# A quantised feed-forward on one core: the rounded activations as packed int8, their guards on GpSimd

## The chip, the cores and the metric

One core of one Trainium2 chip runs the whole kernel in one launch. The metric is the device time of that core in microseconds, the median of 3 runs. The operands come from device memory and the result goes back there.

## The reference, cut to what matters

```python
# x: (128, 32, 256) f32; cond: (128,) int; cond_w: (200, 32, 32); w1: (1024, 256); w2: (256, 1024)
def act_quant(x):                       # one scale for each row
    scale = 127.0 / clip(max(abs(x), axis=-1, keepdims=True), 1e-5)
    return clip(round(x * scale), -128, 127) / scale
def weight_quant(w):                    # one scale for each weight
    scale = 1.0 / clip(mean(abs(w)), 1e-5)
    return clip(round(w * scale), -1, 1) / scale
y   = einsum('bct,bcd->bdt', x, cond_w[cond])
h   = gelu(act_quant(y) @ weight_quant(w1).T)         # tanh form
out = x + act_quant(h) @ weight_quant(w2).T
```

All rounded values are small integers, so the kernel multiplies integers held as bf16 and puts the scales back afterwards.

## The kernel before

The 128 samples of 32 rows are 4096 rows of 256 numbers. A tile is 128 rows (four samples), so there are 32 tiles, numbered `s`; two tiles are a pair (16 pairs), four are a quad. Instructions are placed by hand on five queues, one for each engine, with counted semaphores between them; each queue runs strictly in its own order, and the middle of the kernel is a loop over quads on each.

What is done for a pair: TensorE multiplies x by a block-diagonal matrix of the gathered condition weights (`mix_pair`, into `y_ps`, one buffer). VectorE takes the largest magnitudes (`pair_max`), from them a step and its reciprocal (`pair_step`, `pair_inv`) and the scale for the next product (`pair_h_scale`). ScalarE rounds y (`round_pair`, into `y_mag`); TensorE turns it (`turn_pair`, four 128x128 transposes); VectorE copies it out of PSUM (`copy_pair`).

What is done for a tile: TensorE multiplies by the first weight (`up`, four matmuls of 512 columns into one of two `h_ps`); ScalarE applies gelu (`gelu`, into `g`, a ring of four); VectorE takes the row maximum (`tile_max`), then three operations on 128x1 (`tile_step`: guard against zero and the factor 1/127; `tile_o_scale`: the scale of the output; `tile_inv`: the reciprocal). GpSimd rounds the tile (`round_tile`, L307) by one multiply and an add of a large constant, after which the low half of each f32, seen as f16, is 1536 plus the integer. TensorE turns these halves in eight transposes (`turn`, L383, the one buffer `gt_ps`), reading every other f16. ScalarE copies them out (`copy_turned`, L729), subtracting 1536. TensorE multiplies by the second weight (`down`, L399, eight matmuls of 256 columns into the one `o_ps`), and VectorE scales and adds x (`result`, L561).

The orders that matter. TensorE's step for tile s: `up(s)`, `down(s-4)`, in every second step `turn_pair` of one pair and `mix_pair` of the next, then `turn(s-2)`. ScalarE's step: `gelu(s)`, in every second step `round_pair`, then `copy_turned(s-2)`. VectorE has a plain step (`result(s-4)`, `tile_max`, the three small operations) and a step that also serves a pair:

```python
def stage1_step(i, k, pair, n):
    result(s - 4, k); tile_max(s, k); copy_pair(pair - 1, 1 - n); pair_max(pair, n)
    tile_step(s, k); pair_step(pair, n); tile_o_scale(s, k)
    pair_inv(pair, n); pair_h_scale(1 - n); tile_inv(s, k)
```

Ahead of the loop the weights are scaled, rounded (the second one on GpSimd, L298), clipped (VectorE, L587) and turned. Behind it the last pair is turned, four tiles are finished without a new pair, and the last tile is rounded and copied by VectorE itself (L696, L701).

Of the kernel before, what the change touches and what calls it, by code (L numbers as in the profile page):

```python
# [32 lines left out]
U32 = mybir.dt.uint32  # L33
ALU = mybir.AluOpType
# [10 lines left out]
def adaln_ffn(nc: bass.Bass, x: bass.AP, cond: bass.AP, cond_w: bass.AP,  # L45
# [19 lines left out]
    with ExitStack() as ctx:  # L65
# [50 lines left out]
        g_mag = sb("g_mag", [P, RING, H], F32)  # L116
        g_max = sb("g_max", [P, RING], F32)
        g_step = sb("g_step", [P, RING], F32)
# [47 lines left out]
        g_mag_ready = sem("g_mag_ready")  # L166
# [3 lines left out]
        g_max_done, g_step_done, o_scale_done = sem("g_max_done"), sem("g_step_done"), sem("o_scale_done")  # L170
# [5 lines left out]
        def halves(ap):  # L176

            return ap.bitcast(F16).rearrange("p (n two) -> p n two", two=2)[:, :, 0]

# [86 lines left out]
        def _(pool):  # L266
# [37 lines left out]
            pool.reg_mov(scaled, 1)  # L304

            def round_tile(k):
                nc.gpsimd.tensor_scalar(g_mag[:, k, :], g[:, k, :], g_inv[:, k:k + 1], MAGIC,  # L307
                                        ALU.mult, ALU.add).then_inc(g_mag_ready, 1)

            with pool.Fori(0, QUADS - 1):  # L310
                for k in range(QUAD):
                    pool.wait_ge(g_inv_ready, scaled)
                    pool.reg_add(scaled, scaled, 1)
                    round_tile(k)
            for k in range(QUAD - 1):
                pool.wait_ge(g_inv_ready, TILES - QUAD + k + 1)
                round_tile(k)


        @block.tensor  # L320
        def _(pe):
# [46 lines left out]
            def turn(s, k):  # L368

                if isinstance(s, int) and s == TILES - 1:  # L370
                    pe.wait_ge(last_rounded, 1)
                else:
                    pe.wait_ge(g_mag_ready, s + 1)
# [8 lines left out]
                for c in range(HK):  # L382
                    ins = nc.tensor.transpose(turned[:, c * P:(c + 1) * P],  # L383
                                              halves(g_mag[:, k, c * P:(c + 1) * P]), ident[:, :])
                ins.then_inc(gt_ps_ready, 1)

            def down(s, k):
# [10 lines left out]
                for c in range(HK):  # L398
                    ins = nc.tensor.matmul(sums[:, 0:D], g_t[:, k, c * P:(c + 1) * P], w2_t[:, c, :],  # L399
# [64 lines left out]
            for n, bank in enumerate((gt_ps[:, :], o_ps[:, :].bitcast(F16))):  # L464
                for k in range(per_bank):
                    for c in range(DK):
                        at = c * H + (n * per_bank + k) * P
                        ins = nc.tensor.transpose(bank[:, k * D + c * P:k * D + (c + 1) * P],
                                                  halves(w2_mag[:, at:at + P]), ident[:, :])
# [25 lines left out]
        def _(dve):  # L495
# [41 lines left out]
            def tile_step(s, k):  # L537
                dve.wait_ge(g_max_done, s + 1)
                nc.vector.tensor_scalar(g_step[:, k:k + 1], g_max[:, k:k + 1], EPS, INV_QMAX,  # L539
                                        ALU.max, ALU.mult).then_inc(g_step_done, 1)  # L540

            def tile_o_scale(s, k):
                nc.vector.tensor_scalar(o_scale_of(s, k), g_max[:, k:k + 1], EPS, w2_unit[:, :],  # L543
                                        ALU.max, ALU.mult).then_inc(o_scale_done, 1)

            def tile_inv(s, k):
                dve.wait_ge(g_step_done, s + 1)
                nc.vector.reciprocal(g_inv[:, k:k + 1], g_step[:, k:k + 1]).then_inc(g_inv_ready, 1)  # L548
# [40 lines left out]
            def step(i, k):  # L589
# [4 lines left out]
                tile_scales(s, k)  # L594

            def stage1_step(i, k, pair, n):
# [71 lines left out]
            tile_scales(0, 0)  # L668
# [9 lines left out]
            tile_scales(1, 1)  # L678
# [10 lines left out]
            for k in range(QUAD - 1):  # L689
# [4 lines left out]
            tile_scales(last, k)  # L694
# [114 lines left out]
```

## Time and profile before

| | us |
|---|---|
| median of 3 runs (lowest, highest) | 114.73 (113.61, 114.93) |
| span of the profiled execution, first to last instruction | 112.0 |
| TensorE matmul busy | 100.5 (90%) |
| VectorE busy | 97.5 (87%) |
| ScalarE busy | 83.7 (75%) |
| GpSimd busy | 49.0 (44%) |

The profile is one execution. Its span leaves out what lies ahead of the first and behind the last instruction; for this execution only the span is given, and the median of the runs lies 2.7 us above it. TensorE's granted clock is 1.000 over the whole span. "PEld" in the rows is TensorE's weight load, which runs beside its matmuls; a matmul's row is longer than the distance to the next one, since they overlap.

### The profile page before, as it was taken

How to read it: one execution, taken by the hardware profiler on the slowest of the kernel's cores; microseconds unless marked ns; L12 is line 12 of the kernel's file. 1: busy time of each engine (PE TensorE's matmuls, PEld its weight loads, DVE VectorE, ACT ScalarE, POOL GpSimd, SP SyncE). 2: the span in 40 equal slices, each digit the busy share in tenths (PEclk: the TensorE clock that was granted, in tenths of full speed). 3: DMA queues.
4: the chain of work that ended last, by engine and by line, in shares of the span. 5: the costliest groups of instructions: out<-in, count | busy, mean ns of one | idle time of the engine just before them, and what ended most of it. 6: DMA issues, size and time to landing. Idle time of an engine off the chain costs nothing.

```text
span 112.0 us, 2778 instructions
## 1 busy us (share of the span) xinstructions
PE 100.5 (90%) x824; PEld 71.6 (64%) x824; DVE 97.5 (87%) x277; ACT 83.7 (75%) x113; POOL 49.0 (44%) x55
## 2 busy tenths in 40 slices
PE   0878994678999999999999999999999997999990
PEld 0423761346776777777777777787868685767860
DVE  5369789999889999898989898989898989999781
ACT  4028579188898897979797888888797979799810
POOL 6568767244524352616171717171616162534300
PEclk9999999999999999999999999999999999999999
DMA  1998355764402631353135305430202020202025
GB/s 22 310 285 284 85 186 187 212 185 110 111 0 83 200 100 19 107 180 101 20 104 177 105 12 120 161 105 12 94 0 94 0 94 0 94 6 97 0 94 187
DMA packets 14427, 12.15 MB, mean 108 GB/s; under 512 B 4308, under 2 KB 13652, under 8 KB 14420
## 3 DMA queue, kind: packets, MB, share of 16 engines
q1 hardware_dynamic: 14020, 11.41, 33.4%
q0 software_dynamic: 400, 0.66, 2.0%
q8 instruction: 3, 0.05, 0.2%
q14 instruction: 4, 0.03, 0.1%
HBM read 7.34 MB, written 4.72 MB: 108 GB/s over the span
## 4 chain that ended last, share of the span: by engine, by line
PE 71%; DVE 11%; issue 5%; DMA 4%; ACT 4%; POOL 1%; SPq 1%; ACTq 0%; POOLq 0%
PE o_ps L399 20%; PE h_ps L362 20%; PE y_ps L351 12%; PE gt_ps L383 12%; DMA w_in<-in_w 4%; DVE g_max L530 3%; PE yt_ps L329 3%; PE h_ps L399 2%; DVE y_max L506 1%; PE h_ps L422 1%; DVE mix L582 1%; ACT g L722 1%; POOL g_mag L307 1%; DVE w_mag L587 1%; PE h_ps L445 1%
## 5 line engine op out<-in xcount | busy, mean ns | idle before, releaser
L307 POOL TENSOR_SCALAR g_mag<-g,g_inv 128x1024 f32<-128x1024 f32 x31 | 35.5, 1145 | 50.1 <-DVE g_inv L548 50.1
L530 DVE TENSOR_REDUCE g_max<-g 128x1 f32<-128x1024 f32 x32 | 38.8, 1212 | 2.7 <-ACT g L722 2.5
L722 ACT ACTIVATE g<-h_ps,h_scale 128x1024 f32<-128x1024 f32 x32 | 35.8, 1120 | 3.0 <-PE h_ps L362 3.0
L729 ACT ACTIVATE g_t<-gt_ps 128x1024 bf16<-128x1024 f16 x30 | 30.8, 1027 | 9.5 <-PE gt_ps L383 9.5
L362 PE MATMUL h_ps<-w_t,y_t 128*128 128x512 bf16 x128 | 32.7, 379 | 0.8 <-DVE y_t L525 0.8
L399 PE MATMUL o_ps<-w_t,g_t 128*128 128x256 bf16 x224 | 29.0, 273 | 0.1
L399 PEld LDWEIGHTS o_ps<-w_t,g_t 128*128 128x128 bf16 x224 | 21.8, 98 | 8.8 <-issue 0.5
L383 PE MATMUL gt_ps<-ident,g_mag 128*128 128x128 f16 x248 | 18.9, 219 | 0.8 <-POOL g_mag L307 0.4
L383 PEld LDWEIGHTS gt_ps<-ident,g_mag 128*128 128x128 f16 x248 | 16.2, 98 | 4.1 <-POOL g_mag L307 0.8
L351 PE MATMUL y_ps<-x_all,mix 128*128 (+1 forms) x64 | 17.9, 403 | 0.4 <-ACT mix L743 0.4
L362 PEld LDWEIGHTS h_ps<-w_t,y_t 128*128 128x128 bf16 x128 | 11.2, 98 | 9.0 <-DVE y_t L525 1.2
L561 DVE SCALAR_TENSOR_TENSOR x_all<-o_ps,o_scale,x_all 128x256 f32 (+1 forms) x28 | 13.4, 479 | 2.8 <-PE o_ps L399 2.0
L713 ACT ACTIVATE y_mag<-y_ps,y_inv 128x256 f32<-128x256 f32 x32 | 13.4, 473 | 1.4 <-DVE y_inv L516 1.4
L351 PEld LDWEIGHTS y_ps<-x_all,mix 128*128 128x128 f32 x64 | 11.2, 196 | 2.5 <-issue 1.4
L506 DVE TENSOR_REDUCE y_max<-y_ps 128x2 f32<-128x512 f32 x16 | 10.9, 681 | 1.0 <-PE y_ps L351 1.0
L287 POOL DMA_INDIRECT mix_rows<-in_cond_w,row_of x8 | 8.5, 1064 | 3.4 <-issue 2.1
L329 PE MATMUL yt_ps<-ident,y_mag 128*128 128x128 f16 x64 | 6.2, 220 | 2.3 <-ACT y_mag L713 2.2
L329 PEld LDWEIGHTS yt_ps<-ident,y_mag 128*128 128x128 f16 x64 | 4.6, 98 | 3.8 <-ACT y_mag L713 3.6
L422 PE MATMUL h_ps<-zeros 128*128 128x512 bf16 x18 | 6.9, 545 | 0.0
L525 DVE TENSOR_SCALAR y_t<-yt_ps 128x512 bf16<-128x512 f16 x16 | 6.6, 415 | 0.0
L543 DVE TENSOR_SCALAR o_scale<-g_max,w_unit 128x1 f32<-128x1 f32 x32 | 6.5, 204 | 0.0
L539 DVE TENSOR_SCALAR g_step<-g_max 128x1 f32<-128x1 f32 x32 | 4.8, 149 | 0.6
(67 smaller groups left out, 64.8 us busy)
## 6 DMA issues: line engine op xcount, KB each, us to landing
out<-x_all SPq DMA_DIRECT2D x15, 256.0 KB, 2.2
x_all<-in_x SPq DMA_DIRECT2D x7, 512.0 KB
w_in<-in_w SPq DMA_DIRECT2D x2, 512.0 KB, 4.4
w_in<-in_w SPq DMA_DIRECT2D x4, 256.0 KB, 3.0
x_all<-in_x SPq DMA_DIRECT2D x2, 256.0 KB, 5.2
mix_dram<-mix_samples SPq DMA_DIRECT2D x1, 512.0 KB, 3.1
mix<-mix_dram SPq DMA_DIRECT2D x24, 16.0 KB, 1.8
out<-x_all SPq DMA_DIRECT2D x2, 128.0 KB, 1.9
```

The lines of the kernel that those rows point to most:

```text
L307: nc.gpsimd.tensor_scalar(g_mag[:, k, :], g[:, k, :], g_inv[:, k:k + 1], MAGIC, ALU.mult, ALU.add).then_inc(g_mag_ready, 1)
L329: ins = nc.tensor.transpose(yt_ps[:, (e * DK + c) * P:(e * DK + c + 1) * P], halves(y_mag[:, n, e * D + c * P:e * D + (c + 1) * P]), ident ...
L351: ins = nc.tensor.matmul(y_ps[:, e * D:(e + 1) * D], diag[:, k * P:(k + 1) * P], x_all[:, bass.ds((2 * pair + e) * D, D)], start=True, sto ...
L362: ins = nc.tensor.matmul(h_ps[k % 2][:, n * HALF:(n + 1) * HALF], y_t[:, k // 2, (k % 2) * D + c * P:(k % 2) * D + (c + 1) * P], w1_t[:, c ...
L383: ins = nc.tensor.transpose(turned[:, c * P:(c + 1) * P], halves(g_mag[:, k, c * P:(c + 1) * P]), ident[:, :])
L399: ins = nc.tensor.matmul(sums[:, 0:D], g_t[:, k, c * P:(c + 1) * P], w2_t[:, c, :], start=(c == 0), stop=(c == HK - 1))
L506: nc.vector.tensor_reduce(y_max[:, 2 * n:2 * n + 2], y_ps[:, :].rearrange("p (e t) -> p e t", e=2), AX.X, ALU.max, apply_absolute_value=Tr ...
L530: nc.vector.tensor_reduce(g_max[:, k:k + 1], g[:, k, :], AX.X, ALU.max, apply_absolute_value=True).then_inc(g_max_done, 1)
L561: nc.vector.scalar_tensor_tensor(row, sums[:, 0:D], o_scale_of(s, k), row, ALU.mult, ALU.add).then_inc(result_ready, 1)
L713: ins = nc.scalar.activation(y_mag[:, n, e * D:(e + 1) * D], y_ps[:, e * D:(e + 1) * D], ACT.Copy, scale=y_inv[:, 2 * n + e:2 * n + e + 1] ...
L722: nc.scalar.activation(g[:, k, :], h_ps[k % 2][:, :], ACT.Gelu_apprx_tanh, scale=h_scale[:, k:k + 1]).then_inc(g_ready, 1)
L729: nc.scalar.activation(g_t[:, k, :], turned[:, :], ACT.Copy, bias=-HALF_OFFSET).then_inc(g_t_ready, 1)
```

## The change

GpSimd now writes the rounded tile as int8 (`g_int`), by a multiply alone. Two neighbouring int8 are one f16 pattern, so four transposes of 128x128 f16 move the 1024 columns, and the copies out of PSUM read int8 and subtract nothing. After the turn the even and the odd columns of a stretch of 256 lie interleaved; `down` reads its stationary operand with a step of two elements, and the second weight is turned in the matching order. VectorE keeps the maximum and a reciprocal of the unguarded maximum; the guard, the factor 127 and the output's scale are two 128x1 operations on GpSimd ahead of the rounding. The pair's operations in `stage1_step` stand in another order.

```diff
+        def every_other(row, c, part):
+            return row.rearrange("p (c n two) -> p c n two", c=HK // 2, two=2)[:, c, :, part]
...
+            def o_scale_tile(k, place=None):
+                at = k if place is None else place
+                nc.gpsimd.tensor_scalar(o_scale[:, at:at + 1], g_max[:, k:k + 1], EPS, w2_unit[:, :],
+                                        ALU.max, ALU.mult).then_inc(o_scale_done, 1)
+            def guard_tile(k):
+                nc.gpsimd.tensor_scalar(g_inv[:, k:k + 1], g_rec[:, k:k + 1], 1.0 / EPS, QMAX,
+                                        ALU.min, ALU.mult).then_inc(g_inv_ready, 1)
             def round_tile(k):
-                nc.gpsimd.tensor_scalar(g_mag[:, k, :], g[:, k, :], g_inv[:, k:k + 1], MAGIC,
-                                        ALU.mult, ALU.add).then_inc(g_mag_ready, 1)
+                nc.gpsimd.tensor_scalar(g_int[:, k, :], g[:, k, :], g_inv[:, k:k + 1], 1.0,
+                                        ALU.mult, ALU.mult).then_inc(g_int_ready, 1)
...
-                    pool.wait_ge(g_inv_ready, scaled)
+                    pool.wait_ge(g_rec_done, scaled)
                     pool.reg_add(scaled, scaled, 1)
+                    guard_tile(k)
+                    o_scale_tile(k)
+                    pool.wait_ge(g_inv_ready, guarded)
+                    pool.reg_add(guarded, guarded, 1)
                     round_tile(k)
...
-                for c in range(HK):
+                pairs = g_int[:, k, :].bitcast(F16)
+                for c in range(HK // 2):
                     ins = nc.tensor.transpose(turned[:, c * P:(c + 1) * P],
-                                              halves(g_mag[:, k, c * P:(c + 1) * P]), ident[:, :])
+                                              pairs[:, c * P:(c + 1) * P], ident[:, :])
...
-                    ins = nc.tensor.matmul(sums[:, 0:D], g_t[:, k, c * P:(c + 1) * P], w2_t[:, c, :],
+                    ins = nc.tensor.matmul(sums[:, 0:D], every_other(g_t[:, k, :], c // 2, c % 2), w2_t[:, c, :],
...
-            def tile_scales(s, k):
-                tile_step(s, k)
-                tile_o_scale(s, k)
-                tile_inv(s, k)
+            def tile_rec(s, k):
+                dve.wait_ge(g_max_done, s + 1)
+                nc.vector.reciprocal(g_rec[:, k:k + 1], g_max[:, k:k + 1]).then_inc(g_rec_done, 1)
...
-                tile_step(s, k)
+                tile_rec(s, k)
                 pair_step(pair, n)
-                tile_o_scale(s, k)
+                pair_h_scale(1 - n)
                 pair_inv(pair, n)
-                pair_h_scale(1 - n)
-                tile_inv(s, k)
...
-            nc.vector.tensor_scalar(g_mag[:, k, :], g[:, k, :], g_inv[:, k:k + 1], MAGIC,
-                                    ALU.mult, ALU.add).then_inc(last_rounded, 1)
+            nc.vector.tensor_scalar(g_int[:, k, :], g[:, k, :], g_inv[:, k:k + 1], 1.0,
+                                    ALU.mult, ALU.mult).then_inc(last_rounded, 1)
...
-            nc.vector.tensor_scalar(g_t[:, k, :], gt_ps[:, :], -HALF_OFFSET, None, ALU.add).then_inc(last_turned, 1)
+            nc.vector.tensor_copy(g_t[:, k, :], gt_ps[:, 0:H // 2].bitcast(I8)).then_inc(last_turned, 1)
...
-                nc.scalar.activation(g_t[:, k, :], turned[:, :], ACT.Copy, bias=-HALF_OFFSET).then_inc(g_t_ready, 1)
+                nc.scalar.activation(g_t[:, k, :], turned[:, 0:H // 2].bitcast(I8), ACT.Copy).then_inc(g_t_ready, 1)
```

## Rows read from the trace of the kernel before

**Rows 1.** The page's first part: busy us, share of the span, instructions of each engine.
```profile
PE 100.5 (90%) x824; PEld 71.6 (64%) x824; DVE 97.5 (87%) x277; ACT 83.7 (75%) x113; POOL 49.0 (44%) x55
```

**Rows 2.** The chain that ended last, one pair: start us, us, what.
```profile
61.48 0.86 PE h_ps L362 x4
...
64.36 0.45 PE gt_ps L383 x8
...
66.99 0.86 PE h_ps L362 x4
```

**Rows 3.** Timeline, ScalarE's rounding of y: start, us, engine, operation, count [idle before].
```profile
28.55 0.84 ACT L713 ACTIVATE y_mag<-y_ps,y_inv 128x256 f32<-128x256 f32 x2 [0.86 <-DVE y_inv L516]
33.99 0.84 ACT L713 ACTIVATE y_mag<-y_ps,y_inv 128x256 f32<-128x256 f32 x2 [0.38 <-DVE y_inv L516]
39.37 0.84 ACT L713 ACTIVATE y_mag<-y_ps,y_inv 128x256 f32<-128x256 f32 x2
...
50.23 0.84 ACT L713 ACTIVATE y_mag<-y_ps,y_inv 128x256 f32<-128x256 f32 x2
...
94.31 0.84 ACT L713 ACTIVATE y_mag<-y_ps,y_inv 128x256 f32<-128x256 f32 x2
```

**Rows 4.** Timeline of one turn from reciprocal to reciprocal of y.
```profile
33.72 0.17 DVE L516 RECIPROCAL y_inv<-y_step 128x2 f32<-128x2 f32 x1
...
34.72 1.02 ACT L729 ACTIVATE g_t<-gt_ps 128x1024 bf16<-128x1024 f16 x1
...
35.63 1.12 ACT L722 ACTIVATE g<-h_ps,h_scale 128x1024 f32<-128x1024 f32 x1
...
36.78 1.22 DVE L530 TENSOR_REDUCE g_max<-g 128x1 f32<-128x1024 f32 x1 [0.19 <-ACT g L722]
...
38.25 0.68 DVE L506 TENSOR_REDUCE y_max<-y_ps 128x2 f32<-128x512 f32 x1
...
39.17 0.17 DVE L516 RECIPROCAL y_inv<-y_step 128x2 f32<-128x2 f32 x1
```

**Rows 5.** Groups by line and form: operation, count, busy us, mean ns, idle before.
```profile
L307 POOL TENSOR_SCALAR g_mag<-g,g_inv 128x1024 f32<-128x1024 f32 x31 | 35.5, 1145 | 50.1 <-DVE g_inv L548 50.1
...
L399 PEld LDWEIGHTS o_ps<-w_t,g_t 128*128 128x128 bf16 x224 | 21.8, 98 | 8.8 <-issue 0.5
...
L383 PEld LDWEIGHTS gt_ps<-ident,g_mag 128*128 128x128 f16 x248 | 16.2, 98 | 4.1 <-POOL g_mag L307 0.8 <-ACT w_t L778 0.7 <-DVE g_mag L696 0.4
...
L298 POOL TENSOR_SCALAR w_mag<-w_in,w_scale 128x2048 f32<-128x2048 f32 x1 | 2.0, 2022 | 1.0 <-DVE w_scale L568 1.0
...
L701 DVE TENSOR_SCALAR g_t<-gt_ps 128x1024 bf16<-128x1024 f16 x1 | 0.7, 692 | 0.0
...
L799 POOL MEMSET const-uint8-127<- 128x1 uint8 x1 | 0.1, 117 | 0.0
```

**Rows 6.** Timeline: small and large operations of VectorE and GpSimd that met.
```profile
21.47 0.16 DVE L548 RECIPROCAL g_inv<-g_step 128x1 f32<-128x1 f32 x1
21.55 1.21 DVE L587 TENSOR_SCALAR w_mag<-w_mag 128x2048 f32<-128x2048 f32 x1
21.83 1.92 POOL L307 TENSOR_SCALAR g_mag<-g,g_inv 128x1024 f32<-128x1024 f32 x1 [2.49 <-DVE g_inv L548]
...
23.39 0.38 DVE L511 TENSOR_SCALAR y_step<-y_max 128x2 f32<-128x2 f32 x1
```

**Rows 7.** Timeline of the end.
```profile
96.50 1.11 ACT L722 ACTIVATE g<-h_ps,h_scale 128x1024 f32<-128x1024 f32 x1 [0.44 <-PE h_ps L362]
...
103.11 1.11 ACT L722 ACTIVATE g<-h_ps,h_scale 128x1024 f32<-128x1024 f32 x1
...
105.50 0.15 DVE L539 TENSOR_SCALAR g_step<-g_max 128x1 f32<-128x1 f32 x1
...
105.89 0.75 DVE L696 TENSOR_SCALAR g_mag<-g,g_inv 128x1024 f32<-128x1024 f32 x1
...
107.36 0.69 DVE L701 TENSOR_SCALAR g_t<-gt_ps 128x1024 bf16<-128x1024 f16 x1
```

More of the change, by code:

```diff
@@ L33 @@
 U32 = mybir.dt.uint32
+I8 = mybir.dt.int8
 ALU = mybir.AluOpType
@@ L115, in adaln_ffn @@
         g = sb("g", [P, RING, H], F32)
-        g_mag = sb("g_mag", [P, RING, H], F32)
+        g_int = sb("g_int", [P, RING, H], I8)
         g_max = sb("g_max", [P, RING], F32)
-        g_step = sb("g_step", [P, RING], F32)
+        g_rec = sb("g_rec", [P, RING], F32)
         g_inv = sb("g_inv", [P, RING], F32)
@@ L165, in adaln_ffn @@
         g_inv_ready = sem("g_inv_ready")
-        g_mag_ready = sem("g_mag_ready")
+        g_int_ready = sem("g_int_ready")
         gt_ps_ready = sem("gt_ps_ready")
@@ L304, in _ @@
             pool.reg_mov(scaled, 1)
+            guarded = pool.alloc_register("guarded")
+            pool.reg_mov(guarded, 1)
+            def o_scale_tile(k, place=None):
[5 more added lines that the diff above has]
+                                        ALU.min, ALU.mult).then_inc(g_inv_ready, 1)
             def round_tile(k):
-                nc.gpsimd.tensor_scalar(g_mag[:, k, :], g[:, k, :], g_inv[:, k:k + 1], MAGIC,
-                                        ALU.mult, ALU.add).then_inc(g_mag_ready, 1)
+                nc.gpsimd.tensor_scalar(g_int[:, k, :], g[:, k, :], g_inv[:, k:k + 1], 1.0,
+                                        ALU.mult, ALU.mult).then_inc(g_int_ready, 1)
+            pool.wait_ge(unit_ready, 2)
             with pool.Fori(0, QUADS - 1):
                 for k in range(QUAD):
-                    pool.wait_ge(g_inv_ready, scaled)
+                    pool.wait_ge(g_rec_done, scaled)
                     pool.reg_add(scaled, scaled, 1)
+                    guard_tile(k)
+                    o_scale_tile(k)
+                    pool.wait_ge(g_inv_ready, guarded)
+                    pool.reg_add(guarded, guarded, 1)
                     round_tile(k)
             for k in range(QUAD - 1):
-                pool.wait_ge(g_inv_ready, TILES - QUAD + k + 1)
+                tile = TILES - QUAD + k + 1
+                pool.wait_ge(g_rec_done, tile)
+                guard_tile(k)
+                o_scale_tile(k)
+                pool.wait_ge(g_inv_ready, tile)
                 round_tile(k)
+            pool.wait_ge(g_rec_done, TILES)
+            guard_tile(QUAD - 1)
+            o_scale_tile(QUAD - 1, RING)
         @block.tensor
@@ L466, in _ @@
                     for c in range(DK):
-                        at = c * H + (n * per_bank + k) * P
+                        h = n * per_bank + k
                         ins = nc.tensor.transpose(bank[:, k * D + c * P:k * D + (c + 1) * P],
-                                                  halves(w2_mag[:, at:at + P]), ident[:, :])
+                                                  every_other(halves(w2_mag[:, c * H:(c + 1) * H]), h // 2, h % 2),
+                                                  ident[:, :])
                 ins.then_inc(w2_t_ps, 1)
@@ L667, in _ @@
             copy_pair(1, 1)
-            tile_scales(0, 0)
+            tile_rec(0, 0)
             dve.wait_ge(w2_rounded, 1)
@@ L677, in _ @@
             tile_max(1, 1)
-            tile_scales(1, 1)
+            tile_rec(1, 1)
             stage1_step(0, 2, 3, 1)
@@ L693, in _ @@
             tile_max(last, k)
-            tile_scales(last, k)
+            tile_rec(last, k)
             dve.wait_ge(g_inv_ready, last + 1)
-            nc.vector.tensor_scalar(g_mag[:, k, :], g[:, k, :], g_inv[:, k:k + 1], MAGIC,
-                                    ALU.mult, ALU.add).then_inc(last_rounded, 1)
+            nc.vector.tensor_scalar(g_int[:, k, :], g[:, k, :], g_inv[:, k:k + 1], 1.0,
+                                    ALU.mult, ALU.mult).then_inc(last_rounded, 1)
             result(last - 4, k)
```

17 lines of the change are left out of this document (4 added, 13 removed).

## The prediction

> **What bounds the kernel now.** I read the shares first: TensorE's matmuls are busy 90% of the span and VectorE 87% [rows 1], so one number does not settle it. The chain that ended last says more: through the loop it consists of TensorE's work laid end to end, and a pair of tiles takes 66.99 - 61.48 = 5.51 us there, with two turns of 0.45 us in it [rows 2]. By this view alone TensorE sets the pace, and every removed transpose is time gained.
>
> The third view, the timeline of ScalarE, speaks against that. Early in the loop ScalarE stands idle ahead of rounding y, 0.86 and then 0.38 us, until VectorE delivers the reciprocal [rows 3]. So at that point it is not TensorE that sets the pace, and yet a pair takes 33.99 - 28.55 = 5.44, then 5.38 us; over the four pairs to 50.23 it is 21.68 / 4 = 5.42 us. Following the wait back gives a ring that runs over two engines and leaves TensorE out [rows 3, 4]: reciprocal of y (33.72), rounding y on ScalarE (33.99), the copy of turned g behind it in ScalarE's queue (34.72), the gelu behind that (35.63), the row maximum of this tile on VectorE (36.78), the copy of turned y and the maximum of y behind it (38.25), the step and the next reciprocal (39.17). That is 0.27 + 0.73 + 0.91 + 1.15 + 1.47 + 0.92 = 5.45 us. Each member waits for the one before it, by data or by its place in a queue. So two limits lie 0.1 us apart, TensorE at 5.51 and this ring at about 5.41, and the slower shows.
>
> **The change part by part.** *Turns.* Eight transposes in 0.45 us become four, 0.22 us less for a tile, and TensorE's pair falls from 5.51 to 5.06 us [rows 2]. In the loop this is below the ring, so what becomes late is the reciprocal of y, and TensorE waits some 0.35 us a pair.
>
> *The ring itself.* Of the removed VectorE operations none counts in it: the guard step and the output scale stood between the maximum of y and its reciprocal, but there the pair's own step has to finish anyway, and a reciprocal of g and the pair's scale take their places. The gap of 0.92 us from maximum to reciprocal of y [rows 4] stays. The space that VectorE gains lies in the plain steps, ahead of a maximum that waits for gelu (idle 0.19 [rows 4]), so it is given back there. The one member that changes is ScalarE's copy, now from int8. No row shows ScalarE reading one byte an element from PSUM; f16 takes 1.02 us and f32 with a scale operand 1.12 for 1024 [rows 4], so the width hardly counts and I take no change, with bounds of 0.05 us either way. Ring: 5.41, bounds 5.38 to 5.45 by the turns seen.
>
> From the rounding at 28.55 to that at 94.31 there are 12 turns in 65.76 us [rows 3]. At 5.41 they take 64.92: **-0.84** (bounds -1.2 to -0.35).
>
> *Rounding on GpSimd.* It is in neither limit: GpSimd sat idle 50.1 us [rows 5]. A tile now costs it two 128x1 operations more. None is in the trace; 1024 columns take 1.145 and 2048 take 2.022 us, which leaves about 0.25 us without columns, and a one-byte 128x1 fill takes 0.117 [rows 5]. I take 0.22 each, with bounds 0.12 and 0.29. How long the rounding takes with an int8 output no row says; I take the 1.145 of the f32 form, since the one-byte fill is no oddity; a gain would change nothing, and the upper bound is a rival below. Behind GpSimd's new wait only its own rounding is queued; TensorE's turn waits for that.
>
> *Reading g_t with a step of two.* TensorE loads weights with a step of two f16 today (L383), and takes 98 ns as it does for the packed ones of L399 [rows 5]. Nothing, and TensorE's 0.35 us a pair would cover 20 ns for each of 16 loads.
>
> *Ahead of the loop.* The clip of the second weight (1.21 us) and GpSimd's rounding met: the rounding took 1.92 instead of 1.145 us, and then VectorE's small step took 0.38 us and ended at 23.77, just behind GpSimd at 23.75 [rows 6]. Now VectorE reaches the clip some 0.19 us sooner (the last tile's three small operations take 0.39 [rows 7], and of that one of 0.16 and a hop of 0.04 remain), but GpSimd does two operations ahead of its rounding, 0.44 us, and the small step waits for the rounding to end: 0.26 later. The second tile's two operations fewer give 0.2 back. Net **+0.1** (bounds -0.2 to +0.3).
>
> *Behind the loop* no pair is served, the ring is gone, and three tiles go from gelu 96.50 to gelu 103.11, 2.20 each, which is TensorE's up, down and turn [rows 7]. Three turns shorter by 0.22: **-0.66**; ScalarE's copy and gelu, 0.91 to the next start and 1.12 less the same overlap of 0.11 [rows 4], 1.92 together, stay just inside the 1.98 that remain.
>
> *The last tile* lies on the chain. From step to rounding it took 105.89 - 105.50 = 0.39 us [rows 7]. Now: reciprocal 0.16, 0.2 until GpSimd starts (21.63 to 21.83 [rows 6]), guard 0.22, back 0.04: 0.62, or +0.23. The output scale on GpSimd can meet VectorE's rounding as above: +0.1 (0 to 0.2). The turn gives 0.22 back. VectorE's copy from PSUM took 0.69 us for f16 [rows 5, 7]; int8 is between that and the 1.22 us of an operation that takes one element at a time [rows 4]. I take 1.22, because a pace of two f16 need not be one of two int8: +0.53 (0 to 0.53). Sum **+0.64**.
>
> Of that copy the Trainium skill (VectorE: DVE Perf Modes, Mode 2×_1P) says that two elements a cycle need 16-bit types, and that PSUM allows no other doubling, which fits the 0.69 us of before; by it the term is the +0.53 taken, without it 0, and the sum -1.3 in place of -0.76.
>
> Together +0.1 - 0.84 - 0.66 + 0.64 = -0.76 us against the profiled execution: a span of 111.2 for 112.0. The median lies 2.7 above that span; I carry this over and predict **114.0**. With the bounds the case reaches from 112.3 to 115.4, the runs' own spread included.
>
> **The rivals.** *TensorE keeps the pace.* If the ring could run faster than the early turns show, each pair falls to 5.06: 12 x 5.06 = 60.7 for 65.76, -5.0; with the other terms 109.6 us. For it speaks the unbroken chain of TensorE [rows 2]; against it that a turn of 5.38 to 5.45 us was reached while ScalarE waited for VectorE [rows 3]. 10%.
>
> *GpSimd becomes the bound*, the case on the slower side. If writing int8 is slow, a tile takes its rounding plus 0.44 us, and a pair twice that; from a rounding of 2.3 us on it is over 5.51 us. At 2.6 us a pair takes 6.1: 12 x 0.6 = +7, about 121.5. Against it: it must be more than twice the 1.145 us of today [rows 5]. 7%.
>
> *The small operations meet.* VectorE's step and scale for a pair were held up by GpSimd once [rows 6]. In the new order they come 0.11 and 0.2 us behind the start of g's reciprocal, and GpSimd's guard 0.16 + 0.2 = 0.36 behind it, so they should be through. If the guard comes first, or the previous rounding lasts into them, the ring grows by 0.2 to 0.4 us a pair: 12 x 0.3 = +3.6 and 117.6; from 0.07 on the gain is gone. 6%. The Trainium skill (SBUF — State Buffer, Who interferes with whom) has a VectorE operation of this kind and GpSimd exclude each other, first come first served, as the 1.92 and 0.38 us bear out.
>
> *ScalarE's copy gets dearer with int8.* Each 0.1 us adds 1.2; from 0.26 on it is over 2% slower, at 0.3 us 117.6. 4%.
>
> *The change does not do what it says:* weight loads with a step of two take what the turns give. 28 ns for each of 16 loads would do it, and TensorE stays at 5.51: 115.0. The equal 98 ns speak against it [rows 5]. 3%.
>
> **How the numbers follow.** My case has 70%. About 2% (2.3 us, from 112.4 to 117.0) is what a measurement of this kernel can tell from no change. Of my case 8 points fall below that, the rest within. Faster 0.10 + 0.08 = 0.18; slower 0.07 + half of 0.06 and of 0.04 = 0.12; the same 0.70. The range from 111.5 to 115.9 takes in my case with all bounds, and leaves out the first two rivals and the dear ends of the next two.
>
> **What would show it.** In the profile after: four transposes in 0.22 us; TensorE's chain broken by waits, and ScalarE idle ahead of rounding y until VectorE's reciprocal in nearly every pair, with starts 5.38 to 5.45 us apart; GpSimd's rounding near 1.15 us behind two operations of about 0.2; VectorE's last copy near 1.2 us; gelus at the end 1.98 apart. A spacing of 5.1 would show the first rival, a GpSimd without idle time the second, longer steps or scales of y the third. The prediction is wrong if the ring is not closed as I read it, or if one of its members changes its length.

## Result, and the profile after

The kernel after takes 113.06 us (median of 16 runs, 112.33 to 114.14), the kernel before 114.5 beside it on the same chip (16 runs). The ratio is **0.987 [0.985, 0.989]**: 1.3% faster, some 1.5 us, with an interval from 1.2 to 1.7. The forecast was 0.7 us from 114.73: the direction is right, the size is half.

The page of the changed kernel, its span and the engines' busy time:

```profile
span 111.3 us, 2551 instructions
...
PE 94.8 (85%) x696; PEld 63.9 (57%) x696; DVE 92.8 (83%) x213; ACT 84.4 (76%) x113; POOL 65.8 (59%) x119
```

TensorE lost 5.7 us of work and VectorE 4.7 [rows 1]; GpSimd took on 16.8. The time fell by 1.5, so most of TensorE's gain became waiting. Where it waits begins with the chain that ended last, one pair of it (start, us, what):

```profile
61.56 0.18 ACT y_mag L728
...
61.92 1.02 ACT g_t L744
62.94 1.02 ACT g L737
...
65.53 0.59 DVE y_max L537
```

Before, this stretch of the chain was TensorE's work end to end [rows 2]. Now it runs through ScalarE and VectorE, and TensorE is not in it; over the whole span TensorE's share of that chain falls from 71% to 31%. In some pairs (45.6 to 56.2 us, 67.3 to 77.8) the chain still follows TensorE's work, though, so this view alone does not settle what sets the pace. The list of ScalarE's waits speaks for nearly every pair, 14 of 16 (us in total, times, longest):

```profile
ACT y_mag L728 <- DVE y_inv L547: 5.0, 14, 0.6
```

Before, the same wait came to 1.4 us in 3 places. The timeline after has the turn of [rows 4] again, in the middle of the loop, with the roundings of y ahead of and behind it that answer to [rows 3]:

```profile
28.72 0.84 ACT L728 ACTIVATE y_mag<-y_ps,y_inv 128x256 f32<-128x256 f32 x2 [0.63 <-DVE y_inv L547]
...
60.99 0.16 DVE L547 RECIPROCAL y_inv<-y_step 128x2 f32<-128x2 f32 x1
...
61.19 0.84 ACT L728 ACTIVATE y_mag<-y_ps,y_inv 128x256 f32<-128x256 f32 x2 [0.28 <-DVE y_inv L547]
...
61.92 1.02 ACT L744 ACTIVATE g_t<-gt_ps 128x1024 bf16<-128x1024 int8 x1
...
62.82 1.13 ACT L737 ACTIVATE g<-h_ps,h_scale 128x1024 f32<-128x1024 f32 x1
...
63.98 1.22 DVE L561 TENSOR_REDUCE g_max<-g 128x1 f32<-128x1024 f32 x1 [0.36 <-ACT g L737]
...
65.45 0.68 DVE L537 TENSOR_REDUCE y_max<-y_ps 128x2 f32<-128x512 f32 x1
...
66.37 0.16 DVE L547 RECIPROCAL y_inv<-y_step 128x2 f32<-128x2 f32 x1
...
66.64 0.84 ACT L728 ACTIVATE y_mag<-y_ps,y_inv 128x256 f32<-128x256 f32 x2 [0.42 <-DVE y_inv L547]
...
93.66 0.84 ACT L728 ACTIVATE y_mag<-y_ps,y_inv 128x256 f32<-128x256 f32 x2 [0.28 <-DVE y_inv L547]
```

From reciprocal to reciprocal: 0.20 + 0.73 + 0.90 + 1.16 + 1.47 + 0.92 = 5.38 us, member by member what [rows 4] had, but now in the middle of the loop, where TensorE set the pace before. The 12 turns take 93.66 - 28.72 = 64.94 us, 5.41 each (5.45 and 5.37 by turns).

Ahead of the loop, the timeline that answers to [rows 6]:

```profile
20.50 1.22 DVE L561 TENSOR_REDUCE g_max<-g 128x1 f32<-128x1024 f32 x1
...
22.04 1.21 DVE L604 TENSOR_SCALAR w_mag<-w_mag 128x2048 f32<-128x2048 f32 x1
22.32 1.03 POOL L320 TENSOR_SCALAR g_inv<-g_rec 128x1 f32<-128x1 f32 x1 [2.30 <-DVE g_rec L570]
...
23.44 0.30 POOL L316 TENSOR_SCALAR o_scale<-g_max,w_unit 128x1 f32<-128x1 f32 x1
23.84 1.12 POOL L324 TENSOR_SCALAR g_int<-g,g_inv 128x1024 int8<-128x1024 f32 x1
23.88 0.17 DVE L542 TENSOR_SCALAR y_step<-y_max 128x2 f32<-128x2 f32 x1
```

Now it is GpSimd's guard that waits out the clip (1.03 us), and VectorE's small step, 0.38 us in [rows 6], takes 0.17: it starts 0.04 us behind the rounding on GpSimd and is not held up.

The end, answering to [rows 7]:

```profile
95.85 1.11 ACT L737 ACTIVATE g<-h_ps,h_scale 128x1024 f32<-128x1024 f32 x1 [0.44 <-PE h_ps L391]
...
101.86 1.11 ACT L737 ACTIVATE g<-h_ps,h_scale 128x1024 f32<-128x1024 f32 x1
...
104.25 0.16 DVE L570 RECIPROCAL g_rec<-g_max 128x1 f32<-128x1 f32 x1
...
104.76 0.75 DVE L711 TENSOR_SCALAR g_int<-g,g_inv 128x1024 int8<-128x1024 f32 x1 [0.34 <-POOL g_inv L320]
104.82 0.85 POOL L316 TENSOR_SCALAR o_scale<-g_max,w_unit 128x1 f32<-128x1 f32 x1
...
106.21 1.21 DVE L716 CAST g_t<-gt_ps 128x1024 bf16<-128x1024 int8 x1
...
108.57 0.48 DVE L578 SCALAR_TENSOR_TENSOR x_all<-h_ps,o_scale,x_all 128x256 f32<-128x256 f32 x1 [0.36 <-PE h_ps L429]
```

The three tiles take 101.86 - 95.85 = 6.01 us (6.61 before), the last tile from its gelu to its last result 108.57 - 101.86 = 6.71 (6.08 before: the last result started at 109.19).

The groups that answer to [rows 5]:

```profile
L324 POOL TENSOR_SCALAR g_int<-g,g_inv 128x1024 int8<-128x1024 f32 x31 | 34.5, 1113 | 2.9
...
L744 ACT ACTIVATE g_t<-gt_ps 128x1024 bf16<-128x1024 int8 x30 | 30.7, 1023 | 3.3 <-PE gt_ps L413 3.3
L429 PEld LDWEIGHTS o_ps<-w_t,g_t 128*128 128x128 bf16 x224 | 21.1, 98 | 13.1 <-issue 4.5 <-DVE x_all L578 2.6
```

Rounding to int8 on GpSimd takes 1.113 us (1.145 for f32), ScalarE's copy from int8 1.023, the weight load with a step of two 98 ns as before. In the chain the four transposes of a tile take 0.22 us:

```profile
47.80 0.22 PE gt_ps L413 x4
```

**Three stretches.** The span of the profiled execution fell by only 0.7 us, because that of before had an early start: its first product of y took 1.58 us, and its row maximum of the first tile started at 19.82, against 2.05 us and 20.48 in a second execution of the kernel before and 20.50 after. So kernels are compared by three stretches: *ahead* (start of the first row maximum, L530 or L561, to the fourth rounding of y), *loop* (12 turns from there) and *end* (last rounding of y to the last result), each from start to start. In before and after TensorE's granted clock is 1.00 through all three. Medians and ratios are against the kernel before on the same chip, whose median was 114.5 to 114.7 us in every set.

| kernel | ahead | loop (a pair) | end | median | ratio [95%] |
|---|---|---|---|---|---|
| before | 8.73 | 65.76 (5.48) | 14.88 | 114.5 | |
| after | 8.22 | 64.94 (5.41) | 14.91 | 113.06 | 0.987 [0.985, 0.989] |
| b_again | 8.73 | 65.76 (5.48) | 14.89 | 114.45 | 1.000 [0.997, 1.004] |
| e_half_turns | 8.72 | 65.20 (5.43) | 14.19 | 112.99 | 0.988 [0.981, 0.994] |
| e_turns | 9.51 | 65.21 (5.43) | 14.72 | 113.60 | 0.993 [0.989, 0.996] |
| e_guard | 8.21 | 66.01 (5.50) | 15.03 | 114.61 | 0.997 [0.994, 1.001] |
| e_late_scale | 8.76 | 64.98 (5.42) | 14.87 | 113.58 | 0.990 [0.986, 0.993] |
| b_no_hold | 8.51 | 65.77 (5.48) | 14.89 | 114.51 | 0.997 [0.994, 1.001] |
| b_pair_first | 9.33 | 68.05 (5.67) | 14.89 | 116.64 | 1.016 [1.007, 1.024] |
| a_pair_first | 8.22 | 66.80 (5.57) | 14.92 | 114.82 | 0.998 [0.994, 1.002] |
| a_copy_first | 9.07 | 65.27 (5.44) | 14.91 | 114.62 | 0.997 [0.992, 1.002] |
| b_mid | 9.45 | 65.53 (5.46) | 14.89 | 114.55 | 0.999 [0.996, 1.003] |
| a_mid | 8.21 | 62.40 (5.20) | 14.92 | 110.23 | 0.960 [0.956, 0.965] |
| a_mid_tail | 8.22 | 62.40 (5.20) | 14.51 | 110.19 | 0.960 [0.953, 0.966] |

Names with b_ are the kernel before with an edit, names with a_ the kernel after with one. In e_turns, b_mid and b_pair_first TensorE's granted clock falls to 0.50 for some 3 us from 21 or 22 us on (1.2 GHz, the lower of its two levels), so their stretch ahead is not compared; b_mid makes up for it in its first turn (5.03 us), and its other eleven take 5.50 each. In a_copy_first the new order already acts ahead of the loop. Of equal starts the change is -0.51 ahead, -0.82 in the loop, +0.03 at the end: -1.30 us, inside the measured interval.

### The profile page after: what moved, and what is told of

Read it like the earlier page. It is cut to its first block, busy times and chain, and to the rows that moved or that the text cites. A ratio compares the mean times of both kernels' runs of the same rounds, so it can differ in the third digit from the quotient of the medians.

```text
span 111.3 us, 2551 instructions
## 1 busy us (share of the span) xinstructions
PE 94.8 (85%) x696; PEld 63.9 (57%) x696; DVE 92.8 (83%) x213; ACT 84.4 (76%) x113; POOL 65.8 (59%) x119
## 4 chain that ended last, share of the span: by engine, by line
PE 31%; DVE 25%; ACT 18%; issue 15%; DMA 5%; POOL 3%; SPq 1%; ACTq 0%; DVEq 0%; POOLq 0%
PE o_ps L429 9%; PE h_ps L391 9%; ACT g L737 7%; ACT g_t L744 6%; DVE y_max L537 6%; PE y_ps L380 6%; DVE g_max L561 5%; DMA w_in<-in_w 5%; DVE y_t L556 4%; DVE x_all L578 2%; POOL g_int L324 2%; PE gt_ps L413 2%; ACT y_mag L728 2%; PE yt_ps L358 1%; DVE y_step L542 1%
## 5 line engine op out<-in xcount | busy, mean ns | idle before, releaser
L561 DVE TENSOR_REDUCE g_max<-g 128x1 f32<-128x1024 f32 x32 | 38.8, 1213 | 4.5 <-ACT g L737 4.4
L324 POOL TENSOR_SCALAR g_int<-g,g_inv 128x1024 int8<-128x1024 f32 x31 | 34.5, 1113 | 2.9
L744 ACT ACTIVATE g_t<-gt_ps 128x1024 bf16<-128x1024 int8 x30 | 30.7, 1023 | 3.3 <-PE gt_ps L413 3.3
L429 PEld LDWEIGHTS o_ps<-w_t,g_t 128*128 128x128 bf16 x224 | 21.1, 98 | 13.1 <-issue 4.5
L320 POOL TENSOR_SCALAR g_inv<-g_rec 128x1 f32<-128x1 f32 x32 | 7.9, 247 | 27.2 <-DVE g_rec L570 26.7
L578 DVE SCALAR_TENSOR_TENSOR x_all<-o_ps,o_scale,x_all 128x256 f32 (+1 forms) x28 | 13.5, 483 | 4.4 <-PE o_ps L429 1.5
L413 PE MATMUL gt_ps<-ident,g_int 128*128 128x128 f16 x124 | 12.0, 219 | 0.9 <-POOL g_int L324 0.7
L316 POOL TENSOR_SCALAR o_scale<-g_max,w_unit 128x1 f32<-128x1 f32 x32 | 10.0, 313 | 3.1
L413 PEld LDWEIGHTS gt_ps<-ident,g_int 128*128 128x128 f16 x124 | 9.1, 98 | 4.3 <-POOL g_int L324 1.2
L452 PE MATMUL h_ps<-zeros 128*128 128x512 bf16 x18 | 5.7, 469 | 0.0
```

Source lines behind the costliest of these rows:

```text
L324: nc.gpsimd.tensor_scalar(g_int[:, k, :], g[:, k, :], g_inv[:, k:k + 1], 1.0, ALU.mult, ALU.mult).then_inc(g_int_ready, 1)
L413: ins = nc.tensor.transpose(turned[:, c * P:(c + 1) * P], pairs[:, c * P:(c + 1) * P], ident[:, :])
L429: ins = nc.tensor.matmul(sums[:, 0:D], every_other(g_t[:, k, :], c // 2, c % 2), w2_t[:, c, :], start=(c == 0), stop=(c == HK - 1))
L561: nc.vector.tensor_reduce(g_max[:, k:k + 1], g[:, k, :], AX.X, ALU.max, apply_absolute_value=True).then_inc(g_max_done, 1)
L578: nc.vector.scalar_tensor_tensor(row, sums[:, 0:D], o_scale_of(s, k), row, ALU.mult, ALU.add).then_inc(result_ready, 1)
L744: nc.scalar.activation(g_t[:, k, :], turned[:, 0:H // 2].bitcast(I8), ACT.Copy).then_inc(g_t_ready, 1)
```

## Experiments

Two questions were open. Which limit sets the pace of the loop: a ring over ScalarE and VectorE close under TensorE's own time, or something that the change itself brought? And why did the stretch ahead of the loop get shorter, where the forecast had it longer?

### The pace of the loop

**b_again.** The kernel before once more, with no edit, as a measure of what two executions differ by.

> The kernel before, unchanged, for its spread. The changed kernel's runs take about 1.75 us more than their spans; by that the profiled execution of before (span 112.0) belongs to a time near 113.75, while the median of its runs is 114.5. If the profiled execution was one of the short ones, the spans here lie around 112.7 and differ ahead of the loop, while the rounding of y still comes every 5.5 us. If instead the loop varies, the spacing of that rounding changes with the span.

Measured: ratio 1.000, the three stretches equal to 0.01 us. But the start is not equal:

```profile
10.80 2.05 PE L351 MATMUL y_ps<-x_all,mix 128*128 128x256 f32 x4 [0.36 <-ACT mix L743]
...
20.48 1.22 DVE L530 TENSOR_REDUCE g_max<-g 128x1 f32<-128x1024 f32 x1
...
24.05 0.38 DVE L511 TENSOR_SCALAR y_step<-y_max 128x2 f32<-128x2 f32 x1
```

Everything from the row maximum on is shifted by 0.66 us against [rows 6], and the small step takes 0.38 us again. So that hold belongs to the kernel before, and the start does not: spans mislead here, stretches don't.

**e_half_turns.** The kernel before with four of the eight turns of a tile, in all tiles but one; half of the turned columns are left out. Nothing else of the change is in it.

```diff
-                for c in range(HK):
+                for c in range(HK if turned is yt_ps else HK // 2):
```

> The kernel before with four of the eight turns in all tiles but one; half of the turned columns are left out, all copies and products stay. Ring theory (reciprocal of y, rounding, copy, gelu, maxima): the rounding of y comes every 5.41 us, 12 turns give -1.1 against 65.8, the four tiles at the end and the last turn give -0.7 to -0.9, nothing changes ahead of the loop: -1.6 to -2.0 us in all. TensorE theory: every 5.06 us, -5 in the loop, -6 in all.

Measured: 5.43 us a pair, ratio 0.988. TensorE has 0.45 us a pair less to do and the pair gives back 0.05. In the timeline ScalarE's rounding of y waits for VectorE in the middle of the loop, as after:

```profile
61.49 0.84 ACT L713 ACTIVATE y_mag<-y_ps,y_inv 128x256 f32<-128x256 f32 x2 [0.28 <-DVE y_inv L516]
```

So fewer turns alone give the pace of the changed kernel to 0.02 us, and the limit that shows was there before, 0.1 us below TensorE's. The ratio of e_half_turns is near that of the whole change, but from other parts: -0.56 us in the loop and -0.69 at the end, where the last tile's copy stays f16.

**b_pair_first and a_pair_first.** In a pair's step VectorE does the next pair (copy of turned y, maximum, step, scale, reciprocal) ahead of the row maximum of the tile, in the kernel before and in the kernel after (whose edit is shown); this was meant to open the ring.

```diff
-                tile_max(s, k)
                 copy_pair(pair - 1, 1 - n)
                 pair_max(pair, n)
-                tile_rec(s, k)
                 pair_step(pair, n)
                 pair_h_scale(1 - n)
                 pair_inv(pair, n)
+                tile_max(s, k)
+                tile_rec(s, k)
```

> The kernel before, with VectorE serving the pair (copy, maximum, step, scale, reciprocal of y) ahead of the tile's maximum. It takes gelu and the tile's maximum, 2.1 us, out of the ring and leaves TensorE's work as it is. Ring theory with TensorE at 5.51 us as the second limit: the rounding of y comes every 5.51 us as before, the time moves by less than 0.5 us. Rival, that VectorE alone set the pace: 5.1 us and -4 us.

> The changed kernel with the same order on VectorE. Ring theory: the ring falls well below TensorE's 5.06 us, which becomes the limit; the rounding of y comes every 5.06 to 5.15 us, ScalarE no longer waits for the reciprocal of y, 12 turns give -3.2 to -4.2 against the changed kernel: 109.0 to 110.0 us, 4 to 5% below the kernel before. Rival, that another limit (GpSimd's two small operations, ScalarE) lies at 5.41 too: no change, 113.

Measured: both slower than without the edit, 5.67 and 5.57 us a pair. The edit opened one ring and closed another. Timeline of the kernel after with the edit:

```profile
65.89 1.12 POOL L324 TENSOR_SCALAR g_int<-g,g_inv 128x1024 int8<-128x1024 f32 x1
...
66.60 0.43 DVE L542 TENSOR_SCALAR y_step<-y_max 128x2 f32<-128x2 f32 x1
...
68.68 0.48 DVE L578 SCALAR_TENSOR_TENSOR x_all<-o_ps,o_scale,x_all 128x256 f32 x1
...
69.31 1.03 PE L429 MATMUL o_ps<-w_t,g_t 128*128 128x256 bf16 x8 [0.43 <-DVE x_all L578]
```

The result of a tile (L578) now stands on VectorE behind the whole service of the pair and a row maximum, and TensorE waits for it with the next product, since there is one `o_ps`; TensorE's product, turn and mixing of y lie behind that, and then the pair's service again. The pair's small step also falls into a rounding on GpSimd, 0.43 us in this pair and 0.27 in the one ahead of it, where 0.17 is its length alone. That the row maximum is in the ring, as the expectation had it, is therefore not shown by these two; the place the pair was moved to was the mistake.

**a_copy_first.** The kernel after, with ScalarE's copy of turned g ahead of the rounding of y, and on TensorE the turn of g ahead of turning one pair and mixing the next.

```diff
+                turn(s - 2, (k - 2) % RING)
                 if stage1_n is not None:
                     stage1(i + 1, parity, stage1_n)
-                turn(s - 2, (k - 2) % RING)
...
+                copy_turned(s - 2, (k - 2) % RING)
                 if stage1_n is not None:
                     round_pair(2 * (i + 1) + stage1_n, stage1_n)
-                copy_turned(s - 2, (k - 2) % RING)
```

> The changed kernel with ScalarE copying the turned tile ahead of rounding y and not behind, and TensorE turning the tile ahead of the pair's work and not behind. It takes the 0.9 us of the copy out of the ring of 5.41 us and leaves VectorE's order alone. Ring theory: that ring falls to 4.5 us and TensorE's 5.06 us or another ring a little above it becomes the limit: rounding of y every 5.1 to 5.3 us, -1.3 to -3.5 us against the changed kernel, 109.5 to 111.8 us. Rival, that the ring was not the limit: no change, or slower since the pair's product starts later.

Measured: ratio 0.997, pairs of 5.15 and of 5.6 to 5.8 us by turns. ScalarE's waits:

```profile
ACT g L737 <- PE h_ps L391: 11.9, 14, 2.0
```

The edit takes the copy out of the ring, and one pair in two shows what that is worth. In the other TensorE's turn, now earlier, waits for GpSimd's rounding (1.6 us over 6 places), and the product for gelu stands behind it on TensorE. A miss as a kernel, and half a proof.

**a_mid and b_mid.** In the loop VectorE does only the copy of turned y and the maximum of y ahead of the row maximum; the rest of the order stays. The one step ahead of the loop keeps the old order.

```diff
-            def stage1_step(i, k, pair, n):
+            def stage1_step(i, k, pair, n, early=False):
...
-                tile_max(s, k)
+                if early:
+                    tile_max(s, k)
                 copy_pair(pair - 1, 1 - n)
                 pair_max(pair, n)
+                if not early:
+                    tile_max(s, k)
```

> The changed kernel with, in the loop, the copy of turned y and the maximum of y ahead of the tile's maximum on VectorE, and the pair's step, scale and reciprocal behind it. It takes the 1.5 us of that copy and maximum out of the ring by having them run while VectorE would wait for gelu; what is left is 0.2 + 0.7 + 0.9 + 1.15 + 1.25 + 0.3 = 4.5 us. Ring theory: TensorE's 5.06 us becomes the limit, ScalarE no longer waits for the reciprocal of y: spacing 5.06 to 5.15 us, 12 turns give -3.2 to -4.2 against the changed kernel, 109 to 110 us. Rival, that every order ends at 5.4 us because some other ring is as long: 112.5 to 114 us.

> The kernel before with the same order. Ring theory with TensorE as its second limit: eight turns keep TensorE at 5.51 us, so the spacing stays at 5.50 us and the time within 0.4 us of the kernel before. If the order alone brings the gain: 5.1 us, -4 us.

Measured: after with the edit, **0.960 [0.956, 0.965]** and 5.20 us a pair; before with the same edit, 0.999 and 5.46. The new order of the kernel after in a turn:

```profile
62.38 0.41 DVE L556 TENSOR_SCALAR y_t<-yt_ps 128x512 bf16<-128x512 f16 x1
62.79 0.69 DVE L537 TENSOR_REDUCE y_max<-y_ps 128x2 f32<-128x512 f32 x1
63.40 1.21 DVE L561 TENSOR_REDUCE g_max<-g 128x1 f32<-128x1024 f32 x1
...
64.91 0.16 DVE L547 RECIPROCAL y_inv<-y_step 128x2 f32<-128x2 f32 x1
...
65.18 0.84 ACT L731 ACTIVATE y_mag<-y_ps,y_inv 128x256 f32<-128x256 f32 x2
...
70.34 0.84 ACT L731 ACTIVATE y_mag<-y_ps,y_inv 128x256 f32<-128x256 f32 x2
```

The copy and the maximum of y no longer stand behind a row maximum that waits for gelu, and ScalarE's rounding of y has no idle time ahead of it here: the ring is open. Over the whole kernel its waits for the reciprocal fall from 5.0 us in 14 places to 1.3 in 4, and the row maximum's waits for gelu from 4.4 us to 0.6. In the chain of this kernel TensorE works end to end again for a whole pair, 66.84 - 61.61 = 5.23 us from one turn of y to the next; in others (68.6 to 75.1 us) the chain runs over VectorE. Most pairs take 5.15 us, every fourth 5.30 to 5.36.

```profile
61.61 0.22 PE yt_ps L358 x4
61.83 0.92 PE y_ps L380 x4
...
66.84 0.22 PE yt_ps L358 x4
```

The four kernels make a square. With eight turns the order is worth nothing (0.999), with the old order the whole change is worth 1.3%, and both together 4.0%. That is the mark of two limits close together, each hiding the gain of removing the other.

### Which part of the change does it

**e_turns.** int8 and four turns, with the guard, the output's scale and the reciprocal left on VectorE in their old order. **e_guard** is the other half: f32 and eight turns, with the guard and the output's scale on GpSimd, and the new order.

```diff
                     pool.wait_ge(g_inv_ready, scaled)
                     pool.reg_add(scaled, scaled, 1)
-                    guard_tile(k)
-                    o_scale_tile(k)
                     round_tile(k)
```

(e_turns against after; VectorE keeps `tile_step`, `tile_o_scale`, `tile_inv`.)

```diff
-                    pool.wait_ge(g_inv_ready, scaled)
+                    pool.wait_ge(g_rec_done, scaled)
                     pool.reg_add(scaled, scaled, 1)
+                    guard_tile(k)
+                    o_scale_tile(k)
+                    pool.wait_ge(g_inv_ready, guarded)
+                    pool.reg_add(guarded, guarded, 1)
                     round_tile(k)
```

(e_guard against before; VectorE keeps `tile_rec`.)

> The int8 half of the change alone: packed int8, four turns, but guard, factor and output scale on VectorE as before. From the first row maximum to the fourth rounding of y (8.73 us before, 8.22 in the changed kernel) it should stay at 8.7, if the gain ahead of the loop comes from the operations moved to GpSimd. Ring theory: rounding of y every 5.41 to 5.44 us, -0.6 to -0.8; end: -0.6 for three tiles, +0.4 for the last one's int8 copy less its turn. In all -0.8 to -1.1 us.

> The other half alone: guard, factor and output scale on GpSimd, the order of the pair's operations as in the changed kernel, but rounding to f32 and eight turns. If these operations make the gain ahead of the loop: 8.2 us from the first row maximum to the fourth rounding of y, -0.5; rounding of y every 5.50 us as before, since TensorE is unchanged; the last tile +0.1 to +0.3. In all -0.2 to -0.5 us. Rival, that less work on VectorE speeds the loop: a spacing below 5.45 us and -1 us or more.

Measured: e_turns has the pace, 5.43 us, and 0.993; e_guard has none of it, 5.50, but the whole gain ahead of the loop, 8.21 us for 8.73. In e_guard ScalarE's rounding of y has no wait for VectorE in the middle of the loop:

```profile
45.25 0.83 ACT L721 ACTIVATE y_mag<-y_ps,y_inv 128x256 f32<-128x256 f32 x2
```

TensorE keeps the pace there (this rounding comes 5.55 us behind the one ahead of it, the next 5.47 later), and VectorE's relief is worth nothing in the loop, which even takes back half of the gain ahead of it (66.01 us for 65.76). With four turns the relief is worth 0.27 us there: e_turns takes 65.21 us for the twelve turns, after 64.94. In e_guard the small step ahead of the loop is not held either (23.95, 0.17 us), with GpSimd's rounding starting at 23.91. At the end it pays 0.15 us for the way over GpSimd.

In e_turns the small step is held again (0.38 us), as before. Its 9.51 us ahead of the loop can't be compared with the others, though: the row maximum started early (19.36), and then TensorE's granted clock fell, to 0.50 from 21 to 24 us. The windows of 3 us (PE, PEld, DVE, ACT, POOL busy, granted clock, DMA share, GB/s):

```profile
16.00:19.00 3.00, 1.12 (x7) 0.37 (x6) 2.85 (x10) 2.48 (x6) 2.06 (x2) 1.00 0.58 175
...
22.00:25.00 3.00, 3.00 (x22) 2.13 (x20) 2.69 (x6) 1.54 (x2) 1.28 (x1) 0.60 0.61 173
```

So this run shows the pace and the hold, and its early stretch shows nothing of the move.

### Ahead of the loop

**e_late_scale.** The kernel after, with the output's scale on GpSimd behind the rounding instead of ahead of it (in the loop, as shown, and for the tiles behind it). That puts the rounding where the forecast had reckoned it, 0.3 us sooner.

```diff
                     guard_tile(k)
-                    o_scale_tile(k)
                     pool.wait_ge(g_inv_ready, guarded)
                     pool.reg_add(guarded, guarded, 1)
                     round_tile(k)
+                    o_scale_tile(k)
```

> The changed kernel with the output's scale on GpSimd behind the rounding of its tile and not ahead. The first tile's rounding then starts some 0.4 us sooner, ahead of VectorE's small step for the third pair (which in the changed kernel came 0.04 us behind its start and was not held). If GpSimd's rounding holds such a step until it ends: the step is late by 0.5 to 0.7 us, 8.7 to 8.9 us from the first row maximum to the fourth rounding of y, +0.5 to +0.7 us in all, loop unchanged at 5.41. Rival, that they do not exclude each other there: no change in the time.

Measured: 8.76 us ahead of the loop, 0.54 more than after; the loop is the same. The times, 113.58 us for 113.06, point the same way, but the intervals of their ratios overlap, so the trace decides.

```profile
23.56 1.12 POOL L324 TENSOR_SCALAR g_int<-g,g_inv 128x1024 int8<-128x1024 f32 x1 [0.19 <-POOL g_inv L320]
...
23.90 0.80 DVE L542 TENSOR_SCALAR y_step<-y_max 128x2 f32<-128x2 f32 x1
```

VectorE comes with its small step at the same time as after (23.90 for 23.88), but GpSimd has been rounding for 0.34 us, and the step is held until 24.70, when the rounding is over. That is the hold that the forecast had described, found at its place: from the start of the row maximum the step ends after 4.17 us here and after 3.95 before, 0.22 later where the forecast had 0.26. In the kernel after the step, only 0.04 us behind the rounding's start, escapes the hold. The Trainium skill (SBUF — State Buffer, Who interferes with whom) says that of GpSimd and a VectorE operation in a mode that uses both ports, whoever issues first blocks the other for the whole instruction. The 0.80 us agrees with that; the 0.17 us behind a rounding whose row starts 0.04 us sooner does not, if the start of a row is taken as its issue, so here the measured row decides.

**b_no_hold.** The kernel before, with GpSimd's first rounding put behind the small step of VectorE that it held up.

```diff
+            pool.wait_ge(y_step_done, 3)
             with pool.Fori(0, QUADS - 1):
```

> The kernel before, with GpSimd's first rounding put behind VectorE's step for the third pair, which it held up by 0.21 us. If the hold is what it seems: 8.5 us for 8.73 from the first row maximum to the fourth rounding of y, the step itself 0.17 us and not 0.38, -0.2 us in all, too small for the times but plain in the trace. If not: 8.73 as before.

Measured: the small step takes 0.17 us, and the stretch ahead is 8.51 us for 8.73.

```profile
24.97 0.17 DVE L512 TENSOR_SCALAR y_step<-y_max 128x2 f32<-128x2 f32 x1
...
25.41 1.12 POOL L307 TENSOR_SCALAR g_mag<-g,g_inv 128x1024 f32<-128x1024 f32 x1 [4.49 <-DVE y_step L512]
```

So the hold was worth 0.22 of the 0.51 us; the remaining 0.29 fit VectorE's fewer small operations for the first two tiles (0.19 of it up to the small step, 0.1 behind it). The time of the whole, 0.997 with an interval that takes in 1, is too coarse to see it.

### The end

**a_mid_tail.** a_mid, and ScalarE instead of VectorE copies the last tile's turned g (1.02 us for 1.21, and VectorE is free for the results); the last product waits for ScalarE accordingly.

```diff
-            nc.vector.tensor_copy(g_t[:, k, :], gt_ps[:, 0:H // 2].bitcast(I8)).then_inc(last_turned, 1)
...
             copy_turned(TILES - 2, (TILES - 2) % RING)
+            copy_turned(TILES - 1, (TILES - 1) % RING)
```

> The same order in the changed kernel, and the last tile's int8 copied by ScalarE (1.02 us) and not by VectorE (1.21 us, started 0.24 us late behind a result). If both lie on the chain that ends last: the end is 0.3 to 0.45 us shorter than without. If something else ends last there, no difference between the two.

Measured: the end shrinks from 14.92 to 14.51 us in the profile, but the times, 110.19 and 110.23, don't tell the two apart. With a_mid it is the best version, 4.0% under the kernel before and some 2.9 us under the kernel after.

## Why the forecast was right or wrong, point by point

**The step that failed** is "*Ahead of the loop*": "GpSimd does two operations ahead of its rounding, 0.44 us, and the small step waits for the rounding to end: 0.26 later ... Net +0.1". Measured is -0.51. VectorE did reach the clip and the small step 0.19 us sooner, as forecast (row maximum to step 3.38 us for 3.57), and the second tile brought 0.11 of the 0.2 it was to bring. But the step was not held; it ended 0.40 us sooner instead of 0.26 later. The two operations on GpSimd moved the rounding's start by more than 0.44 us: where nothing disturbs them, in the loop after, 0.71 us lie between the guard's start (57.80) and the rounding's (58.51), and ahead of the loop guard's end (23.35) to rounding's start (23.84) is 0.49 for the output scale alone, since that takes 0.30 and some 0.1 us lie between instructions. I had put two of 0.22 back to back. So the rounding came just too late to hold the step. e_late_scale took the output scale's 0.3 us out and got the hold back, and 0.54 us with it; b_no_hold gave the price of the old hold. The bounds (-0.2 to +0.3) took the hold as given and asked only how long it lasts; that it might not happen at all belonged in them. The term is off by 0.61 us, and that accounts for nearly all of the miss: -0.76 - 0.61 = -1.37 us, for -1.5 measured (-1.2 to -1.7) and -1.30 by the three stretches.

**The loop** was forecast at 64.92 us and took 64.94. The ring was read out of four early turns [rows 3, 4], and the middle of the loop runs at its pace now. The main argument, that TensorE's gain is cut off by a second limit 0.1 us below, is shown by e_half_turns (turns alone give the pace), e_guard (the move alone does not) and the square with a_mid and b_mid. That VectorE's removed operations count for nothing in the loop held but for 0.27 us (e_turns).

**Three tiles at the end**: -0.66 forecast, -0.60 measured. **The last tile**: +0.64 forecast, +0.63 measured, but not by its parts alone. The copy took 1.21 us, as long as a row maximum of as many elements: +0.52. The Trainium skill (VectorE: DVE Perf Modes, Mode 2×_1P) asks for 16-bit types for two results a cycle; the trace agrees, with 0.69 us from f16 and 1.21 from int8. The way over GpSimd cost 0.12 from reciprocal to rounding (0.51 us against 0.39 from step to rounding), 0.11 less than forecast. The output scale did meet VectorE's rounding and took 0.85 us, and nobody waited for it. The shorter turn gave next to nothing: two results stand ahead of the copy in VectorE's queue in both kernels, and the second now ended behind the turn (106.29 for 105.97), so the copy started 0.70 us behind the rounding's end, for 0.72 before. That is 0.12 + 0.52 - 0.02 = 0.62, and that it meets the forecast of 0.64 is luck.

**The anchor.** The 2.7 us between span and median were taken as fixed. They hold some 1.8 us outside the span (113.08 for 111.3 in the profiled execution after) and an early start of that one execution. As the forecast was a difference, this did not enter its size.

**The rivals.** TensorE did not keep the pace as the change stands, but a_mid shows that with another order it nearly does: 5.20 us a pair, against the 5.06 worked out. GpSimd with 65.8 us of work is no bound, ScalarE's copy is not dearer, weight loads are not. The small operations of a pair and GpSimd do meet as that rival had it, but in the pair-first order, not in the change's own.

**Open**: why the first product of y takes 1.58 us in one execution and 2.05 in another; the granted clock is 1.00 there in both executions of the kernel before, and in the kernel after the product takes 2.05 us with a granted clock of 0.50 from 10 to 13 us. What sets the pace of a_mid, with TensorE and VectorE both near full, was not taken apart.

## What to carry to other kernels

When an engine holds the chain from end to end, look for places where it does not, early in the loop or late: the pace reached there tells how far relief on that engine alone can bring the rest (here 5.42 us early in the loop before, 5.41 throughout after), and it costs one subtraction to find. A ring is opened at its member that waits with others queued behind it; moving one instruction past that wait (here the row maximum behind the copy and maximum of y) turned 1.3% into 4%, while moving it behind all five operations of the pair made a new ring. Where two engines lock each other out, the order of arrival is decided by tenths of a microsecond, so the range of such a term must take in that the meeting does not happen.

## What the hardware showed beside that

- A 128x1 operation on GpSimd takes 0.22 us (guard) or 0.30 (output scale, with a scalar read from memory), and some 0.1 us passes to the next instruction: 23.44 + 0.30 to 23.84 in the timeline after.
- A small VectorE operation that starts 0.04 us behind the start of a large one on GpSimd passes in 0.17 us (after and e_guard); one that starts 0.34 behind waits the rest of it out, 0.80. It also goes the other way: the guard on 128x1 took 1.03 us beside VectorE's clip, and the output scale 0.85 beside its last rounding.
- Four transposes of packed int8, seen as f16, take 0.22 us where eight of f16 halves took 0.45, and a weight load that reads every other bf16 takes the same 98 ns.
- In e_turns TensorE was busy 1.12 of 3 us ahead of 19 us and 0.28 of 1 us from 20 to 21; from 21 to 24 us its granted clock was 0.50 (1.2 GHz, the lower of its two levels), while it was busy without a break. Four products for gelu that started at 20.97 took 1.89 us there, and 1.04 in the kernel after at a granted clock of 1.00.
